# Decay factors of the attention heads: one array of 1,280 columns, one multiplication per head

## What was changed

All 1,280 factors move into one array in `S`, over rows of the slot embeddings that have been turned by then. They come in two transfers (256 KB and 384 KB), issued behind the 32 transfers of the stacks and ahead of the first two expert chunks, after a wait for turn 6 of the slot embeddings. Heads 0 to 14 take one multiplication of 1,280 columns, followed by the output of head g - 2; head 15 keeps its two pieces. The counts on the semaphore `head_decayed` follow. The wait of VectorE for the factors stays where it was, for 32 in place of 16.

```diff
--- before.py
+++ after.py
@@ -135,7 +135,6 @@
         run_sum = sb("run_sum", [P, 512], F32)
         rows_2 = sb("rows_2", [P, 2, 512], F32)
         column_max = [rows_2[:, u, :] for u in range(2)]
-        decay_blocks = rows_2[:, :, :].rearrange("p a n -> p (a n)")[:, 0:6 * P]
         qneg = sb("qneg", [P, 512], F32)
         lens_i = sb("lens_i", [P, 1], I32)
         lens_f = sb("lens_f", [P, 1], F32)
@@ -173,7 +172,6 @@
         one16 = kmask[:, :].bitcast(F16)
         ident = cst[:, C_ID:C_ID + P]
         ones = cst[:, C_ONE:C_ONE + P]
-        decay = cst[:, C_DECAY:C_DECAY + QT * P]
 
         def view(buf, at, n, dt, *dims):
 
@@ -214,6 +212,7 @@
         resid = view(S, 0, 4, F32, QT, 512)
         se_nat = view(S, 4, 16, F32, ST, 512)
         y_nat = view(S, 4, 4, F32, QT, H, HD)
+        decay = view(S, 8, 3, F32, 1536)[:, 0:10 * P]
         slots_16 = view(S, 4, 16, F16, E, 2, DC, ES)
         nat = view(S, 20, 4, F32, QT, 512)
         snT = [view(S, 24 + 8 * i, 8, F16, DC, M) for i in range(2)]
@@ -445,7 +444,6 @@
             sp.wait_ge(o_ready, 1)
             sp.dma_start(run_sum[:, :], gamma.partition_broadcast(P)).then_inc(gamma_loaded, 16)
 
-            sp.dma_start(decay_blocks, consts[1][:, C_BLOCKS:C_ALL]).then_inc(blocks_loaded, 16)
             for n in (N_WK, N_WV, N_WP):
                 load(n)
 
@@ -457,6 +455,9 @@
                     for g, part in enumerate(parts):
                         sp.dma_start(stack[HD * g:HD * (g + 1), DC * j:DC * (j + 1), :],
                                      qk[s][part][HD * j:HD * (j + 1), :, :]).then_inc(done[j], 16)
+            sp.wait_ge(turned, TURN_AT[("sn", 6)] + 1)
+            for at, n, src in ((0, QT * P, C_DECAY), (QT * P, 6 * P, C_BLOCKS)):
+                sp.dma_start(decay[:, at:at + n], consts[1][:, src:src + n]).then_inc(blocks_loaded, 16)
             load(N_EXP)
             load(N_EXP + 1)
 
@@ -672,7 +673,7 @@
 
                     act.wait_ge(head_y, g - 1)
                 for i, cols in enumerate(pieces):
-                    act.wait_ge(head_decayed, 2 * (g + 1) - len(pieces) + i + 1)
+                    act.wait_ge(head_decayed, g + i + 1)
                     nc.scalar.activation(prob_16[g % 2][0][:, cols], prob_t[g % 2][:, cols], ACT.Copy).then_inc(head_hi, 1)
 
             head_exponentials(0)
@@ -1086,9 +1087,10 @@
                                                    AX.X, ALU.min)
                 last.then_inc(head_reduced, 1)
 
-            def head_decay(u, cols, factors):
+            def head_decay(u, cols):
                 blocks = psum[:, TURN_BANKS[0][0]:TURN_BANKS[-1][0] + 1, :].rearrange("p a n -> p (a n)")
-                return nc.vector.tensor_tensor(prob_t[u][:, cols], blocks[:, cols], factors, ALU.mult)
+                nc.vector.tensor_tensor(prob_t[u][:, cols], blocks[:, cols], decay[:, cols],
+                                        ALU.mult).then_inc(head_decayed, 1)
 
             def head_reciprocal(g):
                 if g >= 2:
@@ -1117,14 +1119,17 @@
                     for j in range(P // HD):
                         dve.wait_ge(q_stacked[j], STACKED)
                         dve.wait_ge(k_stacked[j], STACKED)
-                head_decay(u, HEAD_PIECES[0], decay).then_inc(head_decayed, 1)
+                if g < H - 1:
+                    head_decay(u, slice(0, NB))
+                else:
+                    for cols in HEAD_PIECES:
+                        head_decay(u, cols)
                 if 2 <= g < H - 1:
                     head_keep(g - 2)
-                head_decay(u, HEAD_PIECES[1], decay_blocks).then_inc(head_decayed, 1)
                 if g < H - 1:
                     head_reciprocal(g)
 
-            dve.wait_ge(blocks_loaded, 16)
+            dve.wait_ge(blocks_loaded, 32)
             for n in range(len(SCORE_BANKS)):
                 head_minimum(0, n)
             qkv_low(2, 2, *(v_nat[i][:, :, 2, :] for i in (1, 0)))
@@ -1579,7 +1584,7 @@
             def turn_head(g):
                 pe.wait_ge(head_exp, 3 * g + 3)
                 if g:
-                    pe.wait_ge(head_decayed, 2 * g)
+                    pe.wait_ge(head_decayed, g)
                 for bank, tiles in TURN_BANKS:
                     for k, at in tiles:
                         for q in range(k, QT):
```

## The computation

```python
def _L0_attn_ref(x, W_attn, W_proj):
    ...
    qkv = x @ W_attn
    q, k, v = jnp.split(qkv, 3, axis=-1)
    ...
    att = jnp.einsum('bhqd,bhkd->bhqk', q, k) * (1.0 / math.sqrt(hd))
    causal = jnp.tril(jnp.ones((T, T), dtype=bool))
    att = jnp.where(causal, att, -jnp.inf)
    att = jax.nn.softmax(att, axis=-1)
    att = att * decay_weight_matrix(T)
    y = jnp.einsum('bhqk,bhkd->bhqd', att, v)
    y = y.transpose(0, 2, 1, 3).reshape(B, T, HEAD_QKV)
    return y @ W_proj
```

## Baseline

| what | value |
|---|---|
| measured time, median of 3 runs | 862.83 us (862.19 to 863.17) |
| span of the profiled execution, slowest core | 839.5 us |
| spans of the 8 cores | 828.7 to 839.5 us |
| busy share of the span: PE, DVE, ACT, POOL | 94%, 72%, 55%, 22% |
| 436 to 444 us (heads), busy of 8 us: PE, DVE, ACT, POOL | 7.05, 7.73, 7.61, 6.24 us |
| DVE L1091, 32 multiplications | first at 421.3 us, last piece at 474.8 us |

### Profiler output for the unedited kernel

The page is one execution under the profiler, slowest core; times in us unless marked ns, Lnnn a source line. Parts: engine busy times, 40 slices in busy tenths (PEclk is TensorE's granted clock), DMA queues, the critical chain, the costliest instruction groups (busy, mean ns, idle before and its releaser), DMA issues.

```text
span 839.5 us, 12874 instructions; the slowest of 8 cores (828.7 to 839.5 us)
## 1 busy us (share of the span) xinstructions
PE 790.5 (94%) x5332; PEld 492.3 (59%) x5332; DVE 606.3 (72%) x679; ACT 463.9 (55%) x641; POOL 188.8 (22%) x94
## 2 busy tenths in 40 slices
PE   4999999989999998998988799999999999999997
PEld 3544444443444443457456655555688888888886
DVE  5877777779768877577599898988675746564662
ACT  3211111136556797635489745667586766686772
POOL 0000000008976666730057500004310000000000
PEclk9999999999999999999999999999999999999999
DMA  5522222223466222222840000001385367336600
GB/s 174 167 101 101 101 100 101 101 100 108 127 215 186 94 103 97 100 82 101 193 110 2 2 2 1 1 1 51 101 251 158 132 214 249 114 140 251 236 17 13
DMA packets 17626, 94.32 MB, mean 112 GB/s; under 512 B 2336, under 2 KB 2848, under 8 KB 7712
## 3 DMA queue, kind: packets, MB, share of 16 engines
q1 hardware_dynamic: 17568, 93.50, 34.0%
HBM read 89.04 MB, written 0.26 MB: 106 GB/s over the span
## 4 chain that ended last, share of the span: by engine, by line
PE 55%; DVE 16%; ACT 12%; DMA 8%; issue 5%; SPq 3%; DVEq 0%; ACTq 0%
PE psum L1398 17%; PE psum L1400 16%; PE psum L1399 16%; DMA raw<-in_first_stream 7%; DVE wlo L871 2%; SPq L458 2%; DVE A L871 2%; ACT whi L529 2%; ACT S L589 2%; ACT A L662 2%; DVE S L994 2%; ACT A L604 2%; DVE S L1333 2%; ACT A L529 2%; DVE A L999 1%
## 5 line engine op out<-in xcount | busy, mean ns | idle before, releaser
L529 ACT ACTIVATE whi<-raw 128x2048 f16<-128x2048 f32 x52 | 99.1, 1906 | 193.3 <-PE psum L1400 168.2
L494 POOL TENSOR_TENSOR run_sum<-run_sum,S 128x512 f32<-128x512 f32 x64 | 119.4, 1866 | 233.9 <-ACT S L569 191.0
L871 DVE SCALAR_TENSOR_TENSOR wlo<-raw,whi 128x2048 f16<-128x2048 f32 x51 | 121.5, 2383 | 52.2 <-ACT whi L529 52.2
L1398 PE MATMUL psum<-whi,A 128*128 128x512 f16 x288 | 110.4, 383 | 7.8 <-DVE A L999 5.1
L1399 PE MATMUL psum<-wlo,A 128*128 128x512 f16 x288 | 110.6, 384 | 0.0
L1400 PE MATMUL psum<-whi,A 128*128 128x512 f16 x288 | 110.4, 383 | 0.0
L1398 PE MATMUL psum<-A,whi 128*128 128x512 f16 (+1 forms) x272 | 100.7, 370 | 4.9 <-DVE wlo L910 4.9
L1399 PE MATMUL psum<-A,whi 128*128 128x512 f16 (+1 forms) x272 | 100.7, 370 | 0.0
L1400 PE MATMUL psum<-A,wlo 128*128 128x512 f16 (+1 forms) x272 | 100.6, 370 | 0.0
L1398 PE MATMUL psum<-S,whi 128*128 128x256 f16 (+1 forms) x304 | 85.3, 281 | 2.3 <-DVE S L901 2.3
L1399 PE MATMUL psum<-S,whi 128*128 128x256 f16 (+1 forms) x304 | 85.3, 281 | 0.0
(11 more groups left out here) (191 smaller groups left out, 1515.1 us busy)
## 6 DMA issues: line engine op xcount, KB each, us to landing
raw<-in_ctx_stream SPq DMA_DIRECT2D x32, 1024.0 KB, 5.9
raw<-in_first_stream SPq DMA_DIRECT2D x16, 1024.0 KB, 10.7
A<-in_first_stream SPq DMA_DIRECT2D x16, 1024.0 KB, 14.5
S<-in_second_stream SPq DMA_DIRECT2D x8, 1024.0 KB, 6.7
raw<-in_square_stream SPq DMA_DIRECT2D x5, 1024.0 KB, 5.8
S<-in_slot_embeds SPq DMA_DIRECT2D x4, 1024.0 KB, 9.8
S<-A SPq DMA_DIRECT2D x32, 128.0 KB, 2.3
A<-in_x SPq DMA_DIRECT2D x4, 256.0 KB, 4.7
```

The costliest lines, as they stand in the source:

```text
L494: nc.gpsimd.tensor_tensor(run_sum[:, :], run_sum[:, :], S[:, tile, :], ALU.add).then_inc(sum_kept, 1)
L529: nc.scalar.activation(flat(w[u][0]), raw[u], ACT.Copy, scale=1.0 if n == N_WQ else UP).then_inc(split_hi, 1)
L871: nc.vector.scalar_tensor_tensor(flat(w[u][1]), raw[u], UP, flat(w[u][0]), ALU.mult, ALU.subtract).then_inc(split_lo, 1)
L1398: nc.tensor.matmul(out_, lhs[0], rhs[0], start=start, stop=False)
```

## Timing with the edit

Run time went up by 0.99%.

The changed kernel takes 871.26 us, median of 5 runs (870.44 to 872.79), against 862.83 us (862.19 to 863.80): 8.4 us slower, ratio 1.0099 (95% interval 1.0083 to 1.0115).

The account below looks back on a forecast made before the run. ScalarE and VectorE were taken as nearly full in the steady heads, with ScalarE's exponentials and copies setting the pace after merging. Sum: 862.8 + 8.8 (late start) - 2.7 (merging) = 868.9 us, range 866.0 to 871.8.

Parts of the forecast that it names:

- The issue of the factors is held back by the stacking: Start of the heads: both factor transfers issue behind the stacking of q and k, at 419.47 and about 420.0 us.
- the rival: Start of the heads: factors land by about 416 us, the wait costs nothing, 860.1 us; faster by over 0.2% had 0.04.
- Factors land 2.7 us after the last stack, with some delay, so the minimum of head 0 starts 9.9 us late: Start of the heads: 655 KB at 245 GB/s need 2.7 us, landing at about 424.3; the minimum started at 414.44 before.
- From that minimum to the first multiplication, 5.9 us, little to shrink: Head 0 into head 1's minimum: a chain of dependent steps before the first multiplication takes another 5.9 us, little shrinkable.
- Nothing in the pipeline swallows the delay: Head pipeline: no slack absorbs the first multiplication ending 8.8 us late, and the chain setting the end runs through it.
- Merging gains 2.7 us, as ScalarE's idle time vanishes and it then sets the pace: Steady heads: one multiplication of about 1.47 us replaces a 1.64 us pair; ScalarE's copy idle time goes, credited 2.7 us.
- TensorE's idle stretch may lower its clock, which would add: Start of the heads: TensorE's idling may lower its granted clock for a while, adding time; no size given.

## Afterwards

### Why the prediction was right on the whole, and where it was off

The main cause of the 8.4 us lost is that VectorE waits, ahead of the minimum of head 0, for factors whose transfers are queued behind the 32 stacking transfers of q and k. With the two transfers put ahead of the stacking, and nothing else changed, the kernel took 839.3 us where the kernel before took 841.8 on the same chip; with the old kernel's transfer alone put behind the stacking, it took 851.0. The single multiplication isn't at fault: beside two multiplications with the same early transfers (841.6 us) it gains 2.3 us.

**The forecast: 868.9 us, 866.0 to 871.8, slower at 0.92.** Measured 871.26 us, so +8.4 where +6.1 was forecast. Direction and mechanism of the loss held. Two terms of the sum were mis-sized and a third, the clock, was left at nothing, all three to the kernel's disfavour: together about 4 us in the heads. About 2 us came back behind the heads, where the forecast had no slack. So the heads alone would have given about 873 us (862.8 + 10.2, an estimate), outside the range; that the time fell inside it is in part luck, errors of opposite sign.

**The issue of the factors is held back by the stacking.** Right. The first of the two transfers went out 21.1 us after the first stacking transfer (440.23 against 419.11), behind all 32 of them; the rival, that the factors land before they are needed, did not come about.

**Factors land 2.7 us after the last stack, with some delay, so the minimum of head 0 starts 9.9 us late.** Mis-sized. It starts 12.0 us late (27.54 us after the first stacking transfer, 15.54 before). The second transfer landed 5.8 us after it was issued, 6.4 us after the issue of the first. The bytes were divided by 245 GB/s, read from a window full of expert weights. No such rate gives the landing: the window 436 to 444 us, in which these transfers are issued, shows 197 GB/s, at which the 655 KB take 3.3 us, and the next shows 290. A row for a transfer of the same size was nearer: the kernel before loads 384 KB of factors too, and they took 7.1 us from issue to landing. First before, then after:

```profile
rows<-in_consts SPq DMA_DIRECT2D x1, 384.0 KB, 7.1
```

```profile
S<-in_consts SPq DMA_DIRECT2D x1, 384.0 KB, 5.8
```

Counted from the second issue, at about 420.0 us, that row alone gives 427.1 where the sum had 424.3; 27.5 us after the first stack is 426.4 on the clock of that trace. The Trainium skill, "DMA: Bandwidth & Descriptors", Anatomy of one DMA, gives for a transfer issued by GpSimd a fixed cost of about 2.0 us besides its bytes. These transfers are issued by SyncE; the 2.1 us that the landing came later than forecast is of that size, though no run here separates such a cost from the queue.

**From that minimum to the first multiplication, 5.9 us, little to shrink.** Right: 446.65 to 452.43, 5.8 us. This chain needs no factors and was held back for nothing, as the run with the later wait shows. With VectorE's wait moved from the minimum to the first multiplication, and the transfers as late as before, the kernel took 842.7 us against 841.8, and the first multiplication started 28.2 us after the first stack in place of 33.3. "DMA: Bandwidth & Descriptors", Rules for kernel authors, in the Trainium skill, advises, to overlap a transfer with compute: "Issue the DMA early, do compute, wait on its semaphore late". VectorE's wait was a step early already, and the change made the issue late as well; mending either one removes most of the loss or all of it (842.7 us with the later wait, 839.3 with the early issue, 841.8 for the kernel before).

**Nothing in the pipeline swallows the delay.** Right within the heads: on the slowest core the first multiplication comes 10.9 us late, the last output 10.1. Wrong behind them. In each pair of cores (0 and 1, 2 and 3, and so on) one ends later; over those four, the stretch from the last output of a head to the end took 360.5 us on average before the change and 358.3 after it (357.9 in a second profile of the changed kernel). On the other four it was 351.8 in both. So 10.2 us of delay in the heads become 8.0 at the end, near the measured 8.4. What shrinks are ScalarE's waits for expert weights: on the same four cores they sum on average to 24.4 us before and 20.4 after. Why they shrink stays open. A later start of that stage alone is not the reason: with 48 products without use put into TensorE's wait the heads end 8.2 us later than before the change, and yet the stretch was 360.4 us and the waits 23.4. Single cores also differ by the clock just behind the last output: where 0.57 was granted in the 4 us past it, as after the change, the work that follows came 1.2 us later than where 1.00 was granted.

The same shortening is seen where only VectorE's wait was moved: it cost 1.0 us and not the 2.7 expected, with heads that end 3.5 us later than before the change and a last stretch about 2 us shorter, on the same average.

**Merging gains 2.7 us, as ScalarE's idle time vanishes and it then sets the pace.** Mis-sized in the steady heads. ScalarE's idle time fell from 2.8 to 1.1 us, not to nothing, and with the transfers ahead of the stacking, the stretch from head 2's multiplication to the last output took 49.0 us with one multiplication against 50.7 with two: 1.7 us. In the kernel's time the same pair differs by 2.3 us, nearer to the forecast; the noise, about 0.9 us in each of the two, is wide enough for both. The step took the fixed part of an instruction, about 165 ns, for what VectorE saves. It saves less, as neighbours overlap: in head 0 the 512-column piece lasts 0.69 us but the next piece starts 0.61 us behind it. With the output of an older head between or behind, a steady head takes from the first multiplication to the reciprocal 1.78 us before and 1.71 after, 0.07 us less; first before, then after:

```profile
446.26 0.68 DVE L1091 TENSOR_TENSOR A<-psum,cst 128x512 f32<-128x512 f32 x1
446.97 0.29 DVE L1103 SCALAR_TENSOR_TENSOR S<-psum,head_rec 128x128 f32<-128x128 f32 x1
447.18 0.95 DVE L1091 TENSOR_TENSOR A<-psum,rows 128x768 f32<-128x768 f32 x1
448.04 0.17 DVE L1096 RECIPROCAL head_rec<-head_sum 128x4 f32<-128x4 f32 x1
```

```profile
477.90 1.48 DVE L1092 TENSOR_TENSOR A<-psum,S 128x1280 f32<-128x1280 f32 x1
479.30 0.28 DVE L1105 SCALAR_TENSOR_TENSOR S<-psum,head_rec 128x128 f32<-128x128 f32 x1
479.61 0.18 DVE L1098 RECIPROCAL head_rec<-head_sum 128x4 f32<-128x4 f32 x1
```

VectorE then has no idle time left, 7.93 us busy of 8, and holds the head at 3.38 us together with ScalarE at 7.86. The duration itself was right, 1.48 us for 1,280 columns. The Trainium skill, "VectorE: DVE Perf Modes", in the section on the TRN2 errata, gives (N + 151)/0.96 ns for an fp32 tensor_tensor addition of N columns; worked out for 1,280 columns that is an estimate of 1,491 ns. The trace has 1,481 for this multiplication, with one operand in PSUM, and nearly agrees.

**TensorE's idle stretch may lower its clock, which would add.** Right, but put at nothing in the sum. After 10.5 us without a product the granted clock was 0.50 between 444 and 452 us, the lower of its two levels (1.2 GHz of 2.4). The ten turns of head 0 took 2.24 us, and from the multiplication of head 0 to that of head 2 it was 8.6 us, where it was 7.6 with the transfers early. With 48 products without use in the wait the clock stayed at 1.00 and it was 7.5, so this term is 1.0 us of the loss in the heads. In the whole time these products won nothing (871.7 to 873.4 us beside 870.7 to 872.8), as the stretch behind the heads took back what they won: on average over the four later cores the heads end 2.0 us sooner than in the changed kernel, and the stretch is 2.1 us longer. The Trainium skill, "TensorE: Matmul & The Clock Gate", What's actually happening, calls the half rate the default that activity lifts; the trace agrees, with 0.50 between 444 and 452 us and 0.99 in the busy window after it.

The sum of the head stage as measured on the slowest core: 10.9 us for the late first multiplication, 1.0 for the restart at the lower clock, less 1.7 for merging, is 10.2; the last output came 90.88 - 80.80 = 10.1 us later.

### What to carry to other kernels

When a change moves a constant into another buffer, its load moves too: look at what stands ahead of it in the queue, and at the first wait that names it, not only at the instruction that uses it. Here 32 small transfers of 0.6 us of issue each stood in front, and a wait one step too early turned 5.8 us of lateness at the multiplication into 10.9. To size the gain of merging two instructions, read their starts in the timeline and not their durations; and to size a landing, look at the row of a transfer of the same size, and not only at bytes over a mean rate (here 7.1 us by the row, and 2.7 by the rate even for the bytes of both transfers, where 5.8 was measured). A gain or loss within one stage is not yet one of the whole: a stage behind it that waits for transfers can take part of it back.

### What the runs showed of the hardware that was not expected

- Two neighbouring VectorE multiplications of 512 and 768 columns last 687 and 948 ns, 1.64 us in sum, but from the start of the first to the end of the second 1.55 us pass; one of 1,280 lasts 1.48.
- In each pair of cores one ended later than the other: 838.1 to 839.5 against 828.7 to 831.2 us before the change. The difference lies behind the heads (360.5 against 351.8 us), where ScalarE waited on average 24.4 us for expert weights on the later cores and 6.3 on the others.
- The cores of one execution can be granted different clocks: in the profile with the 48 extra products, cores 2 to 5 had 0.81 between 200 and 350 us and the others 0.99 to 1.00, and the later cores of the pairs had spans of 869.4 and 871.4 against 846.2 and 848.5 us.
- A transfer of 384 KB issued behind 32 of 128 KB and one of 256 KB landed 5.8 us after its issue, the 128 KB ones at a median of 2.3 us. In the other runs in which factors go out late it was 5.2 to 6.1 us.
